# Attention with a gated feed-forward: small tables spread by TensorE, edge rows asked for earlier, half of the tokens in reverse order

## The chip, the cores and the metric

The kernel runs on all 8 cores of one Trainium2 chip (two dies of four cores). Each core computes one of the 8 batch entries and exchanges nothing with the others. The metric is the time of the slowest core in device microseconds.

## The reference

```python
x = L0_attn_x                       # (8, 1024, 512) float32, one batch entry per core
xn = _layernorm(x, axis=-1)
# attention: 32 query heads, 8 key/value heads, head size 16
q = rope((xn @ wq).reshape(b, s, 32, 16)); k = rope((xn @ wk).reshape(b, s, 8, 16)); v = xn @ wv
scores = einsum("bhqd,bhkd->bhqk", q, repeat(k, 4)) / 16 ** 0.5
scores = where(tril, scores, -inf)
s = softmax(scores) @ repeat(v, 4) @ wo
g = silu(einsum("bsi,oi->bso", xn, weight * scale_weight[:, None]) + bias)
return x + s * g
```

Here `rope` turns even and odd elements of a head by an angle that depends on the position of the token, and `tril` keeps keys up to the query's own position.

## The kernel before, in words

**Stages.** Tokens are rows in tiles of 128 (`NT` = 8); four tiles are one half (`HALF` = 512 columns). The order of TensorE is written out ahead, in `ORDER` = `PROLOGUE` + one list per slot + `TAIL`. The other engines have lists of their own (`DVE_SIDE`, `ACT_SIDE`, `POOL_SIDE`, `SP_SIDE` by slot, and the lists at the start of each engine's function). Engines meet through semaphores alone.

**Prologue.** Each x tile is normalised by VectorE and transposed by TensorE (`("T", t)`) into `xn_T`. Then come the projections, in chunks `("C", job, c)`: E and O are the even and odd elements of the queries of half of the heads, K and V the keys and values, F the feed-forward. `WARM` puts matmuls that nobody reads in front of some operations. VectorE turns the q tile of E and O and the K tile by the tables `cos_sin` and `cos_sin_k` (128 partitions, loaded whole), straight from PSUM (`rope_banks`). Each turned value is split into three bf16 parts, stored to DRAM and loaded again, stacked, as `k_stack` and `q_stack` (96 rows of data). Rows 96 to 127 of both stacks are *edge rows* (`KEDGE`, `QEDGE`): constants with which one matmul makes a triangle.

**Steps.** There are 16 steps, one for each key/value head (4 query heads) and half: step s has head s % 8 and the queries of half s // 8. A step goes through its key tiles, one per slot: 4 tiles in the first half, 8 in the second. In slot z TensorE does `ST` (scores, transposed: four strips of 32 keys side by side, queries in the columns), ScalarE does exp of each of the 4 heads into `probs`, GpSimd masks the 128 columns of the diagonal block, and TensorE does `PV` (the weighted sum with a column of ones) for the tile of two slots before (`LAG`). Only the queries from the tile's own position on are computed, so the four diagonal tiles of a step have 512, 384, 256 and 128 columns.

**Maxima.** Softmax subtracts a maximum for each query that is found ahead: units `A` of the next step compute the same scores in query-major form (`UNITS`, with the edge rows for the triangle), VectorE takes the maximum of each unit (L964), GpSimd splits it into three bf16 parts, `M` transposes them, VectorE copies them to `m_rows`, and SP loads them into `q_stack` in four DMAs (L640), which the first `ST` of the step waits for.

**Masks.** A diagonal tile has columns skipped strip by strip. So that the four strips of the array get equal work, odd tiles hold their strips of keys in turned order. Even tiles are masked by `affine_select` (L1289), turned ones by a product of their bits with a table `keep` (L1286).

**Queues.** The SP queue issues nearly all DMAs in order. After the K parts' first loads (`KFIRST`) stand the bias (`BIAS`, 128 partitions wide), `KEEP` and the remaining edge rows. VectorE waits for the bias at `Y` 0 (L1051), which frees the bank of F 0. The last step's sums are copied in two groups (`GROUPS`), and the tail does the last product with `wo` and the output.

Of the kernel before, what the change touches and what calls it, by code (L numbers as in the profile page):

```python
# [24 lines left out]
I32 = mybir.dt.int32  # L25
ALU = mybir.AluOpType
# [3 lines left out]
CORES, S, D = 8, 1024, 512  # L30
P = 128
BANK = 512
# [24 lines left out]
QUADS = [(s, kt) for s in range(STEPS) for kt in range(HT * (s // KV + 1))]  # L57
# [21 lines left out]
EDGES = ((0, 4), (15, 1), (8, 1), (14, 1), (9, 1), (6, 2), (13, 1), (10, 1), (4, 2), (12, 1), (11, 1))  # L79


def units(s):


    edges = [(block, count, (block + count) * STRIP, s // KV * HALF, True) for block, count in EDGES]
    below = [(block, 1, BANK, 0, False) for block in range(BLOCKS)] if s >= KV else []
    return woven(below, edges) if below else edges
# [30 lines left out]
WARM = {("T", 0): 38, ("C", ("E", 0, 0), 0): 9}  # L118
# [220 lines left out]
def build(nc, x, wqk, wv, wo, wf, wscale, wbias, rope_q, rope_k, edge_q, edge_k, kept, out):  # L339
    with ExitStack() as ctx:  # L340
# [30 lines left out]
        keep = sb("keep", [P, P], I32)  # L371
# [24 lines left out]
        o_t = xn  # L396

# [45 lines left out]
        block = ctx.enter_context(nc.Block())  # L443

# [62 lines left out]

        def rope_step(eng, queue, m, step, mine):
# [3 lines left out]
            if step == 0:  # L512
                eng.wait_ge(table_loaded[1 if m % 3 == 0 else 0], 16 * (m // 3 + 1))
# [17 lines left out]
        def rope_banks(eng, m, step):  # L531
# [7 lines left out]
            if step == 0:  # L539
                eng.wait_ge(table_loaded[0 if i else 1], 16 * (hf + 1))  # L540
# [41 lines left out]
        def transfer(eng, name):  # L582

            kind, n = name[0], name[1]
            if kind == "STORE":
# [63 lines left out]
            elif kind == "TABLE":  # L649
# [729 lines left out]
```

## Time and profile before

| | |
|---|---|
| median of 3 runs | 324.96 us (323.01 to 325.49) |
| the profiled execution | 325.04 us |
| its longest span (core 5) | 323.3 us; the others 318.7 to 322.2 |
| TensorE, matmul busy | 304.3 us, 94% |
| VectorE busy | 244.1 us, 76% |
| ScalarE busy | 196.2 us, 61% |
| GpSimd busy | 147.3 us, 46% |
| chain that ended last | TensorE 69%, VectorE 11%, DMA 7%, ScalarE 5%, GpSimd 1% |
| DMA | 24.35 MB, of it 10.76 MB in the first 60 us |

The span runs from a core's first to its last instruction. The shares of busy time are averages over the prologue (to about 55 us), the steps, and the tail; a matmul counts as busy while any strip of the array works. The profile shows the slowest core unless another is named.

### The profile page before, as it was taken

How to read it: one execution, taken by the hardware profiler on the slowest of the kernel's cores; microseconds unless marked ns; L12 is line 12 of the kernel's file. 1: busy time of each engine (PE TensorE's matmuls, PEld its weight loads, DVE VectorE, ACT ScalarE, POOL GpSimd, SP SyncE). 2: the span in 40 equal slices, each digit the busy share in tenths (PEclk: the TensorE clock that was granted, in tenths of full speed). 3: DMA queues.
4: the chain of work that ended last, by engine and by line, in shares of the span. 5: the costliest groups of instructions: out<-in, count | busy, mean ns of one | idle time of the engine just before them, and what ended most of it. 6: DMA issues, size and time to landing. Idle time of an engine off the chain costs nothing.

```text
span 323.3 us, 13853 instructions; the slowest of 8 cores (318.7 to 323.3 us)
## 1 busy us (share of the span) xinstructions
PE 304.3 (94%) x6063; PEld 182.4 (56%) x6063; DVE 244.1 (76%) x457; ACT 196.2 (61%) x436; POOL 147.3 (46%) x200
## 2 busy tenths in 40 slices
PE   6799978999999999999989999999999999999983
PEld 6775433666646776655646455566565556644540
DVE  3668967657897878999998868869989998722144
ACT  2114022827477568666785765767869788898940
POOL 5110969375767898642423224325133232415353
PEclk9799999799999999999999999999999999999998
DMA  7994694834203440730302003012020200000003
GB/s 165 256 318 105 137 194 111 200 73 113 55 16 76 126 98 4 193 107 5 83 4 55 2 4 117 5 35 86 4 54 3 56 4 4 4 4 0 4 0 133
DMA packets 17650, 24.35 MB, mean 75 GB/s; under 512 B 5310, under 2 KB 11446, under 8 KB 17462
## 3 DMA queue, kind: packets, MB, share of 16 engines
q1 hardware_dynamic: 16630, 22.28, 26.9%
q10 hardware_dynamic: 960, 1.18, 1.2%
q8 instruction: 48, 0.79, 1.0%
q14 instruction: 12, 0.10, 0.1%
HBM read 17.23 MB, written 6.03 MB: 72 GB/s over the span
## 4 chain that ended last, share of the span: by engine, by line
PE 69%; DVE 11%; DMA 7%; ACT 5%; issue 3%; SPq 3%; POOL 1%; DVEq 0%; ACTq 0%
PE st L899 17%; PE o_ps L933 15%; PE pp L746 14%; PE pp L852 13%; DVE mp L964 6%; ACT probs L1197 4%; PE pp L752 3%; DMA bias_bc<-bias 2%; DMA w_qk<-wqk 2%; PE pp L880 2%; DMA k_parts<-parts 2%; PE pp L795 2%; PE pp L861 1%; SPq L640 1%; PE pp L783 1%
## 5 line engine op out<-in xcount | busy, mean ns | idle before, releaser
L1197 ACT ACTIVATE probs<-st 128x512 f32<-128x512 f32 (+3 forms) x384 | 167.5, 496 | 72.7 <-PE st L899 70.9
L964 DVE TENSOR_REDUCE mp<-pp 128x1 f32<-128x512 f32 (+10 forms) x297 | 172.3, 624 | 27.8 <-PE pp L861 18.0
L899 PE MATMUL st<-q_stack,k_stack 99*32 99x512 bf16 (+15 forms) x1536 | 132.3, 313 | 3.6 <-ACT probs L1197 1.8
L852 PE MATMUL pp<-k_stack,q_stack 96*32 96x512 bf16 (+15 forms) x1432 | 114.6, 313 | 1.7 <-DVE mp L964 1.4
L899 PEld LDWEIGHTS st<-q_stack,k_stack 99*32 99x32 bf16 x1536 | 55.7, 96 | 43.3 <-ACT probs L1197 21.0
L933 PE MATMUL o_ps<-probs,v_ones 128*32 128x512 f32 (+3 forms) x704 | 77.6, 483 | 0.3 <-issue 0.3
L852 PEld LDWEIGHTS pp<-k_stack,q_stack 96*32 96x32 bf16 x1432 | 52.0, 95 | 39.5 <-issue 18.2
L1286 POOL TENSOR_TENSOR probs<-probs,keep 128x512 int32<-128x512 int32 x32 | 41.4, 1293 | 36.1 <-ACT probs L1197 36.1
L861 PE MATMUL pp<-k_stack,q_stack 128*32 128x32 bf16 (+1 forms) x980 | 48.2, 186 | 0.1
L1289 POOL TENSOR_SCALAR_AFFINE_SELECT probs<-probs 128x512 f32<-128x512 f32 x32 | 20.3, 634 | 55.9 <-ACT probs L1197 55.8
L861 PEld LDWEIGHTS pp<-k_stack,q_stack 128*32 128x32 bf16 x980 | 34.5, 97 | 14.4 <-issue 9.9
L746 PE MATMUL pp<-w_f,xn_T 128*32 128x512 f32 x256 | 32.9, 594 | 1.9 <-DVE y_f L1051 1.9
L746 PE MATMUL pp<-w_o,a_T 128*32 128x512 f32 x256 | 33.6, 593 | 0.2 <-DVE gate L1068 0.2
L933 PEld LDWEIGHTS o_ps<-probs,v_ones 128*32 128x32 f32 x704 | 25.3, 110 | 5.0 <-issue 1.2
L752 PE MATMUL pp<-xn_T,w_qk 128*128 128x128 f32 (+1 forms) x80 | 16.2, 360 | 2.5 <-DMA w_qk<-wqk 2.5
L746 PE MATMUL pp<-xn_T,w_qk 128*32 128x512 f32 x128 | 17.2, 593 | 0.0
L1155 ACT CAST parts<-ev 128x1024 bf16<-128x1024 f32 (+1 forms) x12 | 10.6, 900 | 10.8 <-DVE ev L563 9.0
L485 POOL TENSOR_TENSOR a_pair<-xn,r_sum 128x256 f32<-128x256 f32 x15 | 9.3, 619 | 13.8 <-DVE r_sum L1029 13.8
L1068 DVE SCALAR_TENSOR_TENSOR y_f<-pp,gate 128x512 f32<-128x512 f32 x3 | 2.1, 691 | 17.5 <-PE pp L746 17.5
L752 PEld LDWEIGHTS pp<-xn_T,w_qk 128*128 128x128 f32 x80 | 11.6, 211 | 6.4 <-issue 6.4
L1022 DVE STREAM_TRANSPOSE xn<-o_sb 128x512 f32<-128x512 f32 (+1 forms) x17 | 11.4, 670 | 4.9 <-ACT o_sb L1172 4.9
L1221 POOL CAST m_parts<-m_both 128x16 bf16<-128x16 f32 x8 | 1.9, 237 | 27.5 <-DVE m_both L969 27.5
(86 smaller groups left out, 265.6 us busy)
## 6 DMA issues: line engine op xcount, KB each, us to landing
q_stack<-q_parts SPq DMA_DIRECT2D x15, 192.0 KB, 3.5
q_parts<-parts SPq DMA_DIRECT2D x9, 256.0 KB, 2.8
x_t<-x SPq DMA_DIRECT2D x8, 256.0 KB, 7.5
out<-x_t SPq DMA_DIRECT2D x8, 256.0 KB, 2.2
q_stack<-q_parts SPq DMA_DIRECT2D x15, 128.0 KB, 3.3
w_qk<-wqk SPq DMA_DIRECT2D x5, 256.0 KB, 9.8
cos_sin<-rope_q SPq DMA_DIRECT2D x2, 512.0 KB, 6.7
w_f<-wf SPq DMA_DIRECT2D x1, 1024.0 KB, 12.5
```

The costliest lines, as they stand in the source:

```text
L746: mm = nc.tensor.matmul(to[rows, :], stationary[:, rows], moving, start=start, stop=stop)
L752: return nc.tensor.matmul(to, stationary, moving, start=start, stop=stop)
L852: mm = nc.tensor.matmul(to[rows, 0:own], q_stack[0:DATA_ROWS, n % QBUF, mine], k_stack[0:DATA_ROWS, first // HALF, g, 0:own], start=True, ...
L861: mm = nc.tensor.matmul(to[rows, own:width], q_stack[:, n % QBUF, mine], k_stack[:, first // HALF, g, None, own:own + STRIP].to_broadcast( ...
L899: mm = nc.tensor.matmul(st[rows, unit % ST_BANKS, skip:n], k_stack[0:ROWS, kt // HT, s % KV, keys_of_strip(kt, j)], q_stack[0:ROWS, s % QB ...
L933: mm = nc.tensor.matmul(o_ps[32 * h:32 * h + 32, first:first + n], v_ones[:, kt, s % KV, :], probs[:, z % PBUF, h, 0:n], start=(kt == 0), ...
L964: nc.vector.tensor_reduce(mp[:, n % 2, 0 if edge else 1, block:block + count], got[:, 0:count * width].rearrange("p (b k) -> p b k", b=cou ...
L1022: nc.vector.transpose(o_t[:, n % 2, cols], o_sb[:, n % 2, cols]).then_inc(o_turned, 1)
L1155: nc.scalar.copy(parts[:, n % 2, part, :, cols], ev[:, n % 2, :, cols]).then_inc(part_copied[n], 1)
L1197: nc.scalar.activation(probs[:, z % PBUF, h, 0:n], st[:, unit % ST_BANKS, 0:n], ACT.Exp).then_inc(exp_done, 1)
L1286: nc.gpsimd.tensor_tensor(bits, bits, keep[:, None, :].to_broadcast([P, R, P]), ALU.mult).then_inc(masked, 1)
L1289: nc.gpsimd.affine_select(out=probs[:, z % PBUF, :, 0:P], in_=probs[:, z % PBUF, :, 0:P], pattern=[[0, R], [1, P]], compare_op=ALU.is_ge, ...
```

## The change

1. **Small tables.** `scale` and `bias` come as one row (`lines`, 1 x 1152, with 128 ones), the first half's rotation tables as 8 rows (`angles`, 8 x 1216, with two 0/1 matrices). Both are issued first on ScalarE's queue. TensorE multiplies them with the ones or the 0/1 matrix, which writes every row to its partitions in PSUM, and ScalarE copies the result to where the loaded tables stood. Four such products stand before the first transposition, four small ones (for `cos_sin_k`) behind it. The first `WARM` count goes from 38 to 8.
2. **Edge rows.** All early `KEDGE` and `QEDGE` DMAs stand together before the first `STORE`; the four broadcast loads of scale, bias and tables and `KEEP` are gone.
3. **Token order.** In each half the last 256 tokens are laid in reverse order, in x, tables and output (on the host). Their key tiles (`reversed_tile`) have their queries at the front of the upper 256 columns, so that every mask is an `affine_select`, and no tile is turned over. `k_stack` holds its two halves swapped, so that the keys of each query block are still one run. The key tiles of a step are taken in the order 0, 3, 1, 2 (last step 0, 1, 3, 2), with 512, 256, 384, 128 columns.

```diff
+LEAD = HT // 2
+def reversed_tile(kt):
+    return kt % HT >= LEAD
+def key_tiles(s):
+    own = (0, 1, 3, 2) if s == STEPS - 1 else (0, 3, 1, 2)
+    return list(range(HT * (s // KV))) + [HT * (s // KV) + u for u in own]
-QUADS = [(s, kt) for s in range(STEPS) for kt in range(HT * (s // KV + 1))]
+QUADS = [(s, kt) for s in range(STEPS) for kt in key_tiles(s)]
@@
-    first = max(kt * P - s // KV * HALF, 0)
-    return first, HALF - first
+    u = kt % HT
+    first, last = (LEAD * P, (u + 1) * P) if reversed_tile(kt) else (u * P, HALF)
+    return first, last - first
@@
-EDGES = ((0, 4), (15, 1), (8, 1), (14, 1), (9, 1), (6, 2), (13, 1), (10, 1), (4, 2), (12, 1), (11, 1))
+EDGES = ((0, 4), (8, 1), (15, 1), (9, 1), (14, 1), (6, 2), (10, 1), (13, 1), (4, 2), (11, 1), (12, 1))
@@
-WARM = {("T", 0): 38, ("C", ("E", 0, 0), 0): 9}
+WARM = {("T", 0): 8, ("C", ("E", 0, 0), 0): 9}
+SPREAD = {("T", 0): ("scale", "bias", "cos", "sin"), ("C", ("E", 0, 0), 0): ("cos_sin_k",)}
@@
-            sp.dma_start(cos_sin[:, :, :], rope_q[0]).then_inc(table_loaded[0], 16)
             load_tile(4)
-            sp.dma_start(cos_sin_k[:, :, :], rope_k[0]).then_inc(table_loaded[1], 16)
@@
-            sp.dma_start(scale_bc[:, :], wscale.rearrange("(a n) -> a n", a=1).to_broadcast([P, D])).then_inc(
-                wf_loaded, 16)
@@
+            def spread_over(name):
+                if name in ("scale", "bias"):
+                    at = 0 if name == "scale" else D
+                    pe.wait_ge(lines_loaded, 16)
+                    mm = whole(spread_bank(name), few_lines[:, 2 * D:2 * D + P], few_lines[:, at:at + D], True, True)
+                else:
+                    pe.wait_ge(angles_loaded, 16)
...
+            act.dma_start(few_lines, lines).then_inc(lines_loaded, 16)
+            act.dma_start(few_angles, angles).then_inc(angles_loaded, 16)
+            for name in SPREAD["T", 0]:
+                copy_spread(name)
+            side(("T", 0))
+            copy_spread("cos_sin_k")
@@
-                    if turned_over(QUADS[z][1]):
-                        bits = probs[:, z % PBUF, :, 0:P].bitcast(I32)
-                        nc.gpsimd.tensor_tensor(bits, bits, keep[:, None, :].to_broadcast([P, R, P]),
-                                                ALU.mult).then_inc(masked, 1)
+                    own, key = (slice(n - P, n), 1) if reversed_tile(QUADS[z][1]) else (slice(0, P), -1)
+                    nc.gpsimd.affine_select(out=probs[:, z % PBUF, :, own], in_=probs[:, z % PBUF, :, own],
+                                            pattern=[[0, R], [-key, P]], compare_op=ALU.is_ge, fill=0.0,
+                                            base=0, channel_multiplier=key).then_inc(masked, 1)
```

TensorE from its first instruction to the first chunk of E, before (`o_ps<-ident` are warm-ups, `pp<-ident,xn` the transposition):

```order
L943 MATMUL o_ps<-ident 128x128 [waits consts]
L943 MATMUL o_ps<-ident 128x128 x37
L880 MATMUL pp<-ident,xn 128x128 [waits normed]
L880 MATMUL pp<-ident,xn 128x128 x3
L943 MATMUL o_ps<-ident 128x128 x9
L752 MATMUL pp<-xn_T,w_qk 128x128 [waits w_qk_loaded0,turned_copied]
```

and the same place in the changed kernel (`st<-probs` and `o_ps<-probs` are the products that spread; the loaded rows lie in the space of `probs`):

```order
L997 MATMUL o_ps<-ident 128x128 [waits consts]
L997 MATMUL o_ps<-ident 128x128 x7
L782 MATMUL st<-probs 128x512 [waits lines_loaded] x2
L782 MATMUL st<-probs 128x512 [waits angles_loaded]
L782 MATMUL o_ps<-probs 128x512 [waits angles_loaded]
L910 MATMUL pp<-ident,xn 128x128 [waits normed]
L910 MATMUL pp<-ident,xn 128x128 x3
L986 MATMUL st<-probs 64x256 [waits spread_copied,angles_loaded]
L986 MATMUL st<-probs 64x256 x3
L997 MATMUL st<-ident 128x128 x9
L782 MATMUL pp<-xn_T,w_qk 128x128 [waits w_qk_loaded0,turned_copied]
```

Four large and four small products now stand between the first warm-ups and the first chunk of E, and 30 warm-ups are gone.

The SP queue behind the first loads of K, before:

```order
L614 DMA k_stack<-k_parts 48x1x1024 [waits stored0_2,stored0_1,stored0_0]
L660 DMA bias_bc<-bias 128x512
L658 DMA keep<-kept 128x128
L663 DMA q_stack<-edge_q 32x4x512
L633 DMA q_stack<-q_parts 48x1x2048 [waits stored1_0]
```

and, in the changed kernel, the queue from the load of `w_f` to the first store of K:

```order
L744 DMA w_f<-wf 128x2048
L690 DMA k_stack<-edge_k 32x2x512
L702 DMA q_stack<-edge_q 32x4x512 x2
L690 DMA k_stack<-edge_k 32x14x512
L702 DMA q_stack<-edge_q 32x4x512 x3
L643 DMA k_parts<-parts 64x2x256 [waits part_copied0]
```

The edge rows have moved ahead of the stores; the bias and `keep` are gone from the place behind the loads of K.

ScalarE in the first step, before (`probs<-st` is exp):

```order
L1197 ACTIVATE probs<-st 128x384 [waits st_full] x4
L1197 ACTIVATE probs<-st 128x256 [waits st_full] x4
L1197 ACTIVATE probs<-st 128x128 [waits st_full,pv_done]
L1197 ACTIVATE probs<-st 128x128 [waits st_full] x3
L1197 ACTIVATE probs<-st 128x512 [waits st_full,pv_done]
```

and in the changed kernel:

```order
L1275 ACTIVATE probs<-st 128x256 [waits st_full] x4
L1275 ACTIVATE probs<-st 128x384 [waits st_full] x4
L1275 ACTIVATE probs<-st 128x128 [waits st_full,pv_done]
L1275 ACTIVATE probs<-st 128x128 [waits st_full] x3
L1275 ACTIVATE probs<-st 128x512 [waits st_full,pv_done]
```

The tiles with 384 and 256 columns have changed places.

## Rows read from the trace of the kernel before

**Rows 1.** Spans of cores: us from first to last instruction, mean granted TensorE clock.
```profile
core 0: 320.3 us, clock 0.998
...
core 5: 323.3 us, clock 0.985
```

**Rows 2.** Chain that ended last, core 5, in order of time: start us, us, what.
```profile
2.65 7.08 DMA w_qk<-wqk
...
36.31 7.14 DMA bias_bc<-bias
...
43.47 0.69 DVE y_f L1051
...
309.64 0.64 POOL probs L1289
...
311.48 1.28 POOL probs L1286
```

**Rows 3.** Timeline of core 5, first 12 us: start us, us, engine, line, operation.
```profile
2.10 4.23 PE L943 MATMUL o_ps<-ident 128*128 128x128 bf16 x38 [2.10 <-POOL ident L1263]
...
3.53 0.69 DVE L990 BATCH_NORM_STATS2 stats<-x_t 128x6 f32<-128x512 f32 x1 [3.53 <-DMA x_t<-x]
...
6.14 0.75 PE L880 MATMUL pp<-ident,xn 128*128 128x128 f32 x4
...
9.87 2.05 PE L752 MATMUL pp<-xn_T,w_qk 128*128 128x128 f32 x8 [2.48 <-DMA w_qk<-wqk]
```

**Rows 4.** Timeline of core 0, engine PE, up to the first M.
```profile
2.11 3.56 PE L943 MATMUL o_ps<-ident 128*128 128x128 bf16 x38 [2.11 <-POOL ident L1263]
...
9.87 1.13 PE L752 MATMUL pp<-xn_T,w_qk 128*128 128x128 f32 x8 [2.22 <-DMA w_qk<-wqk]
...
18.62 3.66 PE L795 MATMUL pp<-xn_T,w_qk 128*32 128x256 f32 x64
...
22.21 7.13 PE L752 MATMUL pp<-xn_T,w_qk 128*128 128x512 f32 x16
...
48.88 0.23 PE L872 MATMUL pp<-ident,m_parts 128*32 128x128 bf16 x2 [0.22 <-POOL m_parts L1227]
```

**Rows 5.** Core 5, window: busy PE, PEld, DVE, ACT, POOL, granted clock, DMA share, GB/s.
```profile
58.00:60.00 2.00, 2.00 (x18) 1.20 (x17) 0.99 (x3) 1.24 (x3) 0.10 (x1) 0.50 1.22 158
```

**Rows 6.** Timeline of core 5, engine PE: first K projection and first M.
```profile
20.11 3.66 PE L795 MATMUL pp<-xn_T,w_qk 128*32 128x256 f32 x64
...
50.98 0.23 PE L872 MATMUL pp<-ident,m_parts 128*32 128x128 bf16 x2 [0.21 <-POOL m_parts L1227]
```

**Rows 7.** Waits, core 5: engine, line, waited for, us in total, times, longest.
```profile
PEld st L899 <- ACT probs L1197: 21.0, 60, 1.4
...
PE pp L746 <- DVE y_f L1051: 1.9, 1, 1.9
```

**Rows 8.** First and last copy of sums by ScalarE; first two core 5, then core 0.
```profile
78.26 0.59 ACT L1172 COPY o_sb<-o_ps 128x512 f32<-128x512 f32 x1
...
313.30 0.37 ACT L1172 COPY o_sb<-pp 128x256 f32<-128x256 f32 x1 [2.06 <-PE pp L928]
...
74.55 0.59 ACT L1172 COPY o_sb<-o_ps 128x512 f32<-128x512 f32 x1
...
309.77 0.37 ACT L1172 COPY o_sb<-pp 128x256 f32<-128x256 f32 x1 [2.05 <-PE pp L928]
```

**Rows 9.** Groups by form, core 5: busy us, mean ns of one, idle before.
```profile
L964 DVE TENSOR_REDUCE mp<-pp 128x1 f32<-128x512 f32 x143 | 94.9, 679 | 10.9 <-PE pp L852 8.9 <-PE pp L861 1.5
...
L861 PE MATMUL pp<-k_stack,q_stack 128*32 128x32 bf16 x676 | 41.3, 180 | 0.0
...
L852 PE MATMUL pp<-k_stack,q_stack 96*32 96x32 bf16 x60 | 3.4, 180 | 0.0
```

**Rows 10.** Timeline of core 5, issues of the SP queue.
```profile
11.95 0.46 SPq L663 DMA_DIRECT2D q_stack<-edge_q  x1
...
27.02 4.24 SPq L599 DMA_DIRECT2D k_parts<-parts  x6
```

More of the change, by code:

```diff
@@ L443, in build, with spread_bank @@
         block = ctx.enter_context(nc.Block())
+        def spread_bank(name):
+            return {"scale": st[:, 0, :], "bias": st[:, 1, :], "cos": st[:, 2, :], "sin": o_ps[:, :],
+                    "cos_sin_k": st[:, 0, :]}[name]
         def wait_read(eng, piece):
@@ L843, in small @@
                         to = bank_of(op)[:, i * width:(i + 1) * width]
[L844 removed]
+                        start, own, last = keys_of_block(block + i) if edge else (0, width, None)
                         turn = in_turn([width] * R)
@@ L862, in small @@
                                 to[rows, own:width], q_stack[:, n % QBUF, mine],
-                                k_stack[:, first // HALF, g, None, own:own + STRIP].to_broadcast([P, times, STRIP]),
+                                k_stack[:, first // HALF, g, None, last:last + STRIP].to_broadcast([P, times, STRIP]),
                                 start=True, stop=True)
@@ L1313, in edge_tables, with placed @@
         row += 1
-    return [np.ascontiguousarray(np.tile(a, (1, BANK // STRIP)).astype(mybir.dt.np(mybir.dt.bfloat16))) for a in (q, k)]
-def kept_of_turned_tile():
+    q, k = (np.tile(a, (1, BANK // STRIP // 2)) for a in (q, k))
+    both = np.concatenate([q, q[:, ::-1]], 1), np.concatenate([k[:, ::-1], k], 1)
+    return [np.ascontiguousarray(a.astype(mybir.dt.np(mybir.dt.bfloat16))) for a in both]
+def placed():
     import numpy as np
-    place = np.arange(P)
-    key = (P // STRIP - 1 - place // STRIP) * STRIP + place % STRIP
-    return np.ascontiguousarray((place[None, :] >= key[:, None]).astype(np.int32))
+    half = np.concatenate([np.arange(HALF // 2), np.arange(HALF - 1, HALF // 2 - 1, -1)])
+    return np.concatenate([half, HALF + half])
 _WEIGHTS = ["L0_attn_wq", "L0_attn_wk", "L0_attn_wv", "L0_attn_wo", "L0_ffn_weight", "L0_ffn_scale_weight",
@@ L1354, in laid_out @@
     wo_rows = wo.reshape(NC, 2, R, HD, D).transpose(0, 2, 1, 3, 4).reshape(NC, P, D)
-    laid = {"wqk": np.concatenate([q_tiles, k_tile]), "wv": wv, "wo": wo_rows, "wf": wf.T, "scale": scale, "bias": bias}
+    laid = {"wqk": np.concatenate([q_tiles, k_tile]), "wv": wv, "wo": wo_rows, "wf": wf.T,
+            "lines": np.concatenate([scale, bias, np.ones(P, np.float32)])[None, :]}
     return {name: np.ascontiguousarray(a) for name, a in laid.items()}
```

151 lines of the change are left out of this document (99 added, 52 removed).

## The prediction

> **What bounds the kernel now.** Read the spans first: core 5 ends at 323.3 us, core 0 at 320.3, all on the same program [rows 1]. The profiled execution took 325.04 us, 1.74 more than its longest span and next to the median of 324.96, so I sum against 323.3 and add 1.74.
>
> Then the chain that ended last [rows 2]. It begins with a DMA, w_qk, issued at 2.65 and landing 7.08 later; it has a second DMA at 36.31, the bias, 7.14 long, with VectorE's y_f behind it; near the end two masks of GpSimd, 0.64 and 1.28 us. In between it is nearly all TensorE.
>
> The timelines tell what the first DMA costs. On core 5 the warm-up and the first transposition are over at 6.9, and the first chunk of E waits until 9.87 and takes 2.05 for eight records [rows 3]; on core 0 it starts at the same 9.87 and takes 1.13 [rows 4]. That is TensorE at 1.2 GHz against 2.4: core 5's clock fell while it was idle. Core 0 reaches the K projection at 18.62 and M at 48.88 [rows 4], core 5 at 20.11 and 50.98 [rows 6]. Core 5 shows the low level a second time after M (granted 0.50 at 58 to 60) [rows 5]. The waits of core 5 name the other loss: 1.9 us in which TensorE waits for y_f, which waits for the bias [rows 7].
>
> From the first to the last copy of sums both cores take the same: 313.30 - 78.26 = 235.04 and 309.77 - 74.55 = 235.22 [rows 8]. So the long middle has one pace, and what is won or lost before 75 us goes one for one to the end. That is the key to the sum.
>
> **The change part by part.**
> *The start on TensorE.* Thirty warm-up matmuls go; in front of the first transposition (T, 0) come four f32 matmuls of 512 columns and, behind it, four of 256 columns with 64 output rows. Eight 128x512 f32 matmuls take 7.13 us [rows 4], 0.89 each at 2.4 GHz, so 1.78 at 1.2. TensorE works in order, so all of this stands ahead of the first chunk of E. When can it start? The first warm-up starts at 2.10 and eight last 8 x 0.107 = 0.9 (38 in 4.23 less a tail) [rows 3]: 3.0. The rows are small and issued at about 0.8 on ScalarE's queue. No row shows so small a load at the start; the nearest is the first x tile, 256 KB, used at 3.53 [rows 3]. I take 3.2 for the first matmul; bounds 2.9 and 5.0. The clock: core 5's 38 ran wholly at the low level until 6.3, core 0's took 3.56, so its last ones were fast from about 4.6 [rows 3, 4]. With the gap at 3.0 I take the later, 6.2. Low until then does 3.0/1.78 = 1.7 matmuls, the other 2.3 take 2.05: done at 8.3. Then (T, 0) 0.65. The four small ones: 256 columns are half of 0.89, two halves side by side, so 2 x 0.45 = 0.9, as far as four strips side by side in K (32 matmuls in 3.66 [rows 4]) allow; 1.8 if not. Nine warm-ups 0.5. The first chunk of E can start at 8.3 + 0.65 + 0.9 + 0.4 = 10.2. On ScalarE the copy of sin (0.59, as a copy of 512 columns in [rows 8]) and that of (T, 0) end at about 9.8, just inside. w_qk is there at 9.7 [rows 2], so **the spreads take the place of the DMA wait**: 0.3 later than now, but TensorE has not been idle and starts at 2.4 GHz. E to K takes 18.62 - 9.87 = 8.75 then [rows 4]: K at 18.95, against 20.11 on core 5. Gain 1.2 there; it could be 0.3 more, and 1.8 less if the lines land at 5.0.
>
> The price of a matmul with 1 or 8 rows of weights is in no row; the nearest are 128 and 96 rows with 32 columns, 180 ns both [rows 9], so I let rows be free and columns cost.
> The Trainium skill, "TensorE: Matmul & The Clock Gate", Part 2, says the same of weight loads: columns set the time, the number of rows does not matter; by it the four spreads cost 3.6 to 7.1 us, and were time to go by rows they would be nearly free and the first chunk of E would wait for w_qk as now, K at 18.6.
>
> On the landing of the rows, the trace has the first x tile in use at 3.53, although four x loads are queued at once [rows 3].
> The Trainium skill, "DMA: Bandwidth & Descriptors", Queues, rings and completion order, has each DMA engine take turns between the rings of SP and ScalarE, by which the small rows need not wait behind the megabyte of x; behind it they would be the late case above.
>
> *Bias.* Its DMA goes; the wait of 1.9 us goes with it [rows 7]. What is late next for y_f is the maximum of unit 0 of A, ahead of it on VectorE, 0.68 [rows 9], which hides nothing new. K to M on core 5 is 30.87, less 1.9 is 29.0; core 0 has 30.26 [rows 4] with a shorter wait of the same kind. So M at 18.95 + 29.0 = 47.95.
>
> *Edge rows early.* Five DMAs (KEDGE 1, QEDGE 1 to 4) leave the crowded time behind the first K loads and stand ahead of the first stores of K. SP's queue is idle from 12.4 to 27.0 [rows 10], so their issue is hidden. As bytes they replace about as many (1.0 MB of tables, scale and bias against 0.96 MB). If they still run at 27, the stores of K wait; the last store of K is issued at about 30.6, which leaves slack. I take 0, bounds -0.5 and +1.0. The tables of the second half and the M rows keep their places.
>
> *ScalarE.* Five copies of 0.59 and two issues at the start, where it is idle (its next work after (T, 0) is (T, 1)); only the sin copy stands near the path.
>
> *Masks.* Half of the 64 masks go from about 1.28 to 0.64 us [rows 2]. In the middle TensorE does not wait for them. At the end the last one is on the chain: gain 0.64.
>
> *Order of key tiles.* 512, 384, 256, 128 columns becomes 512, 256, 384, 128 in 15 of 16 steps, the last keeps 384 in second place. Units of A, their widths and their number are the same. Each slot holds the scores of one tile and the weighing of the tile two before, so the sums of columns in a step of the first half go from 768, 512, 768, 512 to 896, 384, 896, 384. Total work is the same; I take 0, bounds in the rivals.
>
> **Sum.** Core 0 goes from M to its end in 320.3 - 48.88 = 271.4. 47.95 + 271.4 - 0.64 = 318.7 for a core without bad luck. The slowest of eight carries some: core 5 lost 27.3 - 25.7 = 1.6 between M and its first copy of sums, with the low clock [rows 5, 8], but it came after two idle stretches, one of which is gone. I take 1.0. Span 319.7, time **321.4**.
>
> **The rivals.**
> *A, the clock stays low over the spreads* (slower than before). The matmuls with 1 and 8 rows might not lift it, and the stall for the lines breaks the run that lifted it so far. Then four at 1.78 end at 10.3, (T, 0) 11.3, small ones 13.1, warm-ups 14.1; E starts 4.2 later than now and first runs low too, which cost core 5 1.5 up to K (20.11 against 18.62): K at 24.35, M at 53.35, the end at 324.1, and with 1.0 and 1.74 it is 326.9. It decides from a spread's end later than about 10.5. Half of it (the clock rises late, at 9) gives K at 20.35 and 322.8. For it: core 5's 38 all ran low. Against: continuous work did lift core 0.
> *B, the uneven slots cost.* 128 columns in four passes are 0.89/4 = 0.22 us. Two long slots in each of 15 steps are 6.6 us if VectorE, fed evenly by units of A, loses all of it; half gives 324.7, all 328.0. Against: four banks of units, 0.68 each [rows 9], bridge 0.22.
> *C, the new order helps.* Weight loads of scores wait 21.0 us for ScalarE [rows 7]. The slot that also holds the copy of sums now has 256 columns, not 384. If a tenth comes back: 319.3.
> *D, the start is no gain* (lines late at 5.0): K at 20.75, 323.2.
>
> **Chances.** Forecast 0.57, A 0.10, B 0.12, C 0.11, D 0.10. The range, 318.5 to 325.0, takes in C, D, the half of B and the late rise of A. A measurement of this kernel tells a change from none at about 1%, 3.25 us: under 321.7 is faster. The forecast lies astride that line, C below it: faster 0.48, same 0.46, slower 0.06.
>
> **What would show it.** Right: E's first chunk near 10.2 and 1.1 us long on every core; K near 19; no wait for y_f; M near 48 on all cores; first to last copy of sums 235; one mask of 0.64 at the end. Wrong: spreads of 1.78 up to 10, E after 11; the middle longer than 235 by a us or more; a wait of A for k_stack near 39.

## The result and the profile after

The changed kernel takes 330.9 us (median of four), the kernel before 324.8 (median of four): ratio 1.0169, 95% interval [1.0136, 1.0202]. It is 1.7% slower; the forecast was 321.4 us, and its range ended at 325.0. Timed a second time beside other kernels the ratio was 1.0138 [1.0075, 1.0200]. In some executions of any of these kernels cores of one die or of both run at a lower granted clock (one of the four of the changed kernel, 348.3 us), and all ratios, intervals and profiles leave these slow executions out.

The profiled execution took 331.23 us. The spans of its cores, against [rows 1]:

```profile
core 0: 324.2 us, clock 0.998
core 1: 324.4 us, clock 0.997
core 2: 329.3 us, clock 0.986
...
core 5: 327.0 us, clock 0.994
core 6: 327.6 us, clock 0.990
```

All eight are longer than their counterparts, by 2.9 to 10.5 us, so the loss has a part that is common to all and a part that is one core's own.

The common part stands at the start. Timeline of TensorE on core 0, where [rows 4] had E at 9.87 and K at 18.62 (columns: start, duration, engine, line, operation, count):

```profile
2.10 1.03 PE L997 MATMUL o_ps<-ident 128*128 128x128 bf16 x8 [2.10 <-POOL ident L1341]
3.06 5.48 PE L782 MATMUL st<-probs 1*128 1x512 f32 x6
8.35 1.91 PE L782 MATMUL o_ps<-probs 8*128 8x512 f32 x2
10.19 1.13 PE L910 MATMUL pp<-ident,xn 128*128 128x128 f32 x4
11.24 1.97 PE L986 MATMUL st<-probs 8*64 8x256 f32 x8
13.15 1.14 PE L997 MATMUL st<-ident 128*128 128x128 bf16 x9
14.08 1.99 PE L782 MATMUL pp<-xn_T,w_qk 128*128 128x128 f32 x8
...
23.66 3.66 PE L823 MATMUL pp<-xn_T,w_qk 128*32 128x256 f32 x64
```

The rows of scale and bias are there in time: the first spread follows the warm-ups without a wait, at 3.06. But four spreads need from 3.06 to 10.19, 1.78 us each, which is 1.2 GHz. TensorE is never idle from 2.10 on and still not fast at 14.08: the first chunk of E takes 1.99 us, against 1.13 in [rows 4]. E starts at 14.1 on all eight cores, 4.2 to 5.6 later than before, and K at 23.7 to 25.1 (before 18.0 to 20.1).

The part of one core's own is a wait. From the chain that ended last on core 2 (start, duration, what):

```profile
23.96 3.63 PE pp L823 x64
...
31.89 1.57 ACT parts L1219 x2
33.93 3.02 ACTq L677
37.08 4.92 DMA q_parts<-parts
42.02 4.04 DMA q_stack<-q_parts
46.82 1.32 PE pp L776 x8
```

And from the waits of TensorE there (line, waited for, us in total, times, longest):

```profile
PE st L891 <- DMA q_stack<-q_parts: 3.0, 1, 3.0
```

TensorE no longer waits for the bias (y_f, 1.9 us in [rows 7]), but on core 2 it waits 3.0 us for the queries of step 0, because ScalarE's issue of their first load takes 3.02 us (0.66 on core 0 before), and its clock then falls. Window 47 to 50 us of core 2 (busy time of each engine, granted clock 0.52, DMA share, GB/s):

```profile
47.00:50.00 3.00, 3.00 (x32) 1.03 (x28) 2.23 (x4) 1.57 (x2) 1.64 (x3) 0.52 0.77 131
```

SyncE's issues of the six K stores are slow on this core too, 6.13 us where [rows 10] had 4.24:

```profile
30.80 6.13 SPq L643 DMA_DIRECT2D k_parts<-parts  x6
```

M starts at 57.5 on core 2, at 52.5 to 54.9 on the other seven.

The middle is nearly as long as before. Copies of sums on core 0 of the changed kernel, those of steps 6 and 7 and the last step's two:

```profile
152.37 0.58 ACT L1236 COPY o_sb<-o_ps 128x512 f32<-128x512 f32 x1
162.38 0.59 ACT L1236 COPY o_sb<-o_ps 128x512 f32<-128x512 f32 x1
312.14 0.37 ACT L1236 COPY o_sb<-o_ps 128x256 f32<-128x256 f32 x1
313.94 0.37 ACT L1236 COPY o_sb<-pp 128x256 f32<-128x256 f32 x1 [1.43 <-PE pp L961]
```

And of the kernel before:

```profile
148.81 0.58 ACT L1172 COPY o_sb<-o_ps 128x512 f32<-128x512 f32 x1
158.33 0.59 ACT L1172 COPY o_sb<-o_ps 128x512 f32<-128x512 f32 x1
307.36 0.37 ACT L1172 COPY o_sb<-o_ps 128x256 f32<-128x256 f32 x1
```

Step 6 to 7 takes 10.01 us, before 9.52; the last two copies are 1.80 apart, before 2.41 (the later of them is in [rows 8]). The first copy on core 0 starts at 77.5, so from first to last it is 236.4 us, against 235.2 in [rows 8]: the steps lose more than the end wins. The masks of the tail are 0.63 us each now (core 2), where [rows 2] had one of 1.28:

```profile
317.08 0.63 POOL L1362 TENSOR_SCALAR_AFFINE_SELECT probs<-probs 128x512 f32<-128x512 f32 x1 [1.25 <-ACT probs L1275]
```

### The profile page after: what moved, and what is told of

It reads as the page before. It is cut to its first block, busy times and chain, and to the rows that moved or that the text cites. A ratio compares the mean times of both kernels' runs of the same rounds, so it can differ in the third digit from the quotient of the medians.

```text
span 329.3 us, 13828 instructions; the slowest of 8 cores (324.2 to 329.3 us)
## 1 busy us (share of the span) xinstructions
PE 312.0 (95%) x6049; PEld 182.2 (55%) x6049; DVE 241.4 (73%) x457; ACT 199.7 (61%) x441; POOL 126.2 (38%) x200
## 3 DMA queue, kind: packets, MB, share of 16 engines
q1 hardware_dynamic: 15910, 20.91, 24.2%
## 4 chain that ended last, share of the span: by engine, by line
PE 76%; DVE 8%; ACT 5%; DMA 4%; issue 2%; SPq 1%; POOL 1%; ACTq 1%; DVEq 0%; POOLq 0%
PE pp L776 17%; PE st L933 17%; PE o_ps L966 16%; PE pp L882 13%; DVE mp L1027 4%; ACT probs L1275 4%; PE pp L782 2%; PE pp L910 2%; PE st L782 2%; PE pp L891 2%; DMA q_parts<-parts 1%; PE pp L823 1%; SPq L684 1%; DMA q_stack<-q_parts 1%; DMA q_stack<-m_rows 1%
## 5 line engine op out<-in xcount | busy, mean ns | idle before, releaser
L1027 DVE TENSOR_REDUCE mp<-pp 128x1 f32<-128x512 f32 (+10 forms) x297 | 172.4, 625 | 31.3 <-PE pp L891 19.8
L933 PE MATMUL st<-q_stack,k_stack 99*32 99x512 bf16 (+14 forms) x1536 | 131.7, 313 | 4.7 <-ACT probs L1275 2.3
L882 PE MATMUL pp<-k_stack,q_stack 96*32 96x512 bf16 (+15 forms) x1432 | 113.0, 313 | 1.9 <-DVE mp L1027 1.6
L1362 POOL TENSOR_SCALAR_AFFINE_SELECT probs<-probs 128x512 f32<-128x512 f32 x64 | 41.1, 642 | 104.3 <-ACT probs L1275 104.1
L933 PEld LDWEIGHTS st<-q_stack,k_stack 99*32 99x32 bf16 x1536 | 55.8, 96 | 43.7 <-ACT probs L1275 20.5
L966 PE MATMUL o_ps<-probs,v_ones 128*32 128x512 f32 (+3 forms) x704 | 76.2, 483 | 0.0
L882 PEld LDWEIGHTS pp<-k_stack,q_stack 96*32 96x32 bf16 x1432 | 51.1, 96 | 40.1 <-issue 18.1
L891 PE MATMUL pp<-k_stack,q_stack 128*32 128x32 bf16 (+1 forms) x980 | 47.2, 187 | 0.0
L891 PEld LDWEIGHTS pp<-k_stack,q_stack 128*32 128x32 bf16 x980 | 33.7, 98 | 15.3 <-issue 10.8
L776 PE MATMUL pp<-w_f,xn_T 128*32 128x512 f32 x256 | 34.9, 615 | 0.2 <-DVE mp L1027 0.2
L966 PEld LDWEIGHTS o_ps<-probs,v_ones 128*32 128x32 f32 x704 | 24.4, 109 | 4.7
L1219 ACT CAST parts<-ev 128x1024 bf16<-128x1024 f32 (+1 forms) x12 | 10.6, 899 | 10.1 <-DVE ev L607 9.0
L1132 DVE SCALAR_TENSOR_TENSOR y_f<-pp,gate 128x512 f32<-128x512 f32 x3 | 2.1, 692 | 17.6 <-PE pp L776 17.6
L782 PEld LDWEIGHTS pp<-xn_T,w_qk 128*128 128x128 f32 x80 | 11.3, 206 | 3.8 <-issue 3.8
L1228 ACT ACTIVATE gate<-y_f 128x512 f32<-128x512 f32 x8 | 5.0, 628 | 12.5 <-DVE y_f L1115 12.5
```

The costliest lines, as they stand in the source:

```text
L776: mm = nc.tensor.matmul(to[rows, :], stationary[:, rows], moving, start=start, stop=stop)
L782: return nc.tensor.matmul(to, stationary, moving, start=start, stop=stop)
L882: mm = nc.tensor.matmul(to[rows, 0:own], q_stack[0:DATA_ROWS, n % QBUF, mine], k_stack[0:DATA_ROWS, first // HALF, g, start:start + own], ...
L891: mm = nc.tensor.matmul(to[rows, own:width], q_stack[:, n % QBUF, mine], k_stack[:, first // HALF, g, None, last:last + STRIP].to_broadcas ...
L933: mm = nc.tensor.matmul(st[rows, unit % ST_BANKS, a[j]:b[j]], k_stack[0:ROWS, kt // HT, s % KV, keys_of_strip(kt, j)], q_stack[0:ROWS, s % ...
L966: mm = nc.tensor.matmul(o_ps[32 * h:32 * h + 32, first:first + n], v_ones[:, kt, s % KV, :], probs[:, z % PBUF, h, 0:n], start=(kt == 0), ...
```

## The experiments

Sixteen runs of fourteen kernels: 13 is the changed kernel again, 14 the kernel of 8 again and 16 that of 12 again. The table gives the ratio to the kernel before, timed beside it, and from the profile of one execution the means over the eight cores (least to greatest in brackets) of the start of K, of the time from K to the first unit of A, of M to the end, and the longest span; all in us.

| kernel | ratio, 95% interval | K starts | K to A 0 | M to end | longest span |
|---|---|---|---|---|---|
| before | 1 | 19.3 (18.0-20.1) | 19.4 | 272.0 | 323.3 |
| changed | 1.0169 [1.0136, 1.0202] | 24.3 (23.7-25.1) | 20.5 (19.3-22.5) | 271.4 | 329.3 |
| changed, again | 1.0138 [1.0075, 1.0200] | 24.7 (24.1-25.2) | 19.8 (19.3-20.6) | 270.8 | 325.7 |
| 1 tables as before | 1.0171 [1.0133, 1.0209] | 19.1 (18.4-20.1) | 25.5 (23.6-28.6) | 271.3 | 330.5 |
| 2 and old edges | 1.0042 [1.0000, 1.0085] | 18.9 (18.3-19.9) | 20.0 (19.3-23.4) | 272.6 | 323.9 |
| 3 spreads, old edges | 1.0127 [1.0087, 1.0167] | 24.6 (23.7-26.2) | 20.1 (19.3-20.8) | 271.0 | 326.9 |
| 4 warm 38 | 1.0142 [1.0097, 1.0188] | 26.2 (23.7-28.0) | 19.3 | 270.8 | 328.6 |
| 5 before, one row | one execution | 22.1 (21.4-22.8) | 19.9 | 271.5 | 326.3 |
| 6 before, 128 rows | one execution | 18.5 (18.2-18.8) | 19.8 | 271.5 | 324.3 |
| 7 spreads, 128 rows | 1.0101 [1.0064, 1.0137] | 24.0 (23.3-25.1) | 19.6 | 271.8 | 326.4 |
| 8 tile order | one execution | 24.2 (23.7-24.9) | 20.4 (19.3-23.1) | 269.8 | 327.5 |
| 9 before, early edges | 1.0239 [1.0193, 1.0284] | 18.7 (18.0-19.5) | 24.5 (22.7-27.9) | 271.4 | 328.9 |
| 10 combined | 1.0038 [1.0008, 1.0068] | 23.6 (22.6-24.8) | 19.8 (19.3-21.6) | 270.2 | 325.5 |
| 11 masks, reversal | 1.0004 [0.9969, 1.0039] | 18.3 (17.6-19.6) | 19.3 | 269.8 | 320.8 |
| 12 bias in gap | 0.9948 [0.9912, 0.9984] | 18.4 (18.0-19.3) | 20.5 (19.3-22.4) | 269.5 | 321.4 |
| 16 bias in gap, again | 0.9951 [0.9917, 0.9984] | 18.7 (17.8-19.8) | 20.3 (19.4-21.4) | 270.0 | 320.0 |
| 14 tile order, again | 1.0097 [1.0056, 1.0138] | 24.0 (23.8-24.8) | 20.0 (19.3-21.1) | 269.2 | 324.1 |
| 15 bias at 23 | 0.9989 [0.9962, 1.0016] | 18.6 (17.9-20.0) | 21.2 (19.3-24.4) | 270.1 | 324.0 |

**The clock.** The cleanest pair puts four matmuls of 512 columns, whose result nobody reads, into the kernel before:

```diff
-WARM = {("T", 0): 38, ...
+WARM = {("T", 0): 8, ...
+                if op == ("T", 0):
+                    for _ in range(4):
+                        nc.tensor.matmul(o_ps[:, :], ident[0:1, :], ident[0:1, None, :].to_broadcast([1, 4, P]),
+                                         start=True, stop=True)
```

and, in the second, `ident[0:P, ...]` in the place of `ident[0:1, ...]`.

> The kernel before, with 8 warm-up matmuls in place of 38 and behind them four float32 matmuls of one row of weights and 512 columns, the shape of the spread of the scale, on the identity that is there already; nothing waits for their result. Theory (matmuls with few rows don't lift the clock): all four take 1.71 us, and E starts at 12 to 12.5 us at half pace, its first chunk taking 1.7 to 2 us; K at about 22.5. Rival (what holds the clock down is not the rows but the kind or the length of the work): the same as in the run with 128 rows.

> As the run with one row, but the four matmuls contract over 128 rows of the identity; columns, type and count are the same. Theory: the clock rises after the first two or so, the last ones take 0.86 us, E starts at 9.9 to 10.5 us at full pace and K at 18.6 to 20. Rival: as with one row, E at 12 to 12.5 at half pace.

Core 4, TensorE's timeline, with one row:

```profile
3.06 7.19 PE L946 MATMUL o_ps<-ident 1*128 1x512 f32 x8
...
12.07 2.02 PE L752 MATMUL pp<-xn_T,w_qk 128*128 128x128 f32 x8
...
22.78 1.50 PE L795 MATMUL pp<-xn_T,w_qk 128*32 128x256 f32 x24
```

The same with 128 rows:

```profile
2.93 5.58 PE L946 MATMUL o_ps<-ident 128*128 128x512 f32 x8
...
9.66 1.16 PE L752 MATMUL pp<-xn_T,w_qk 128*128 128x128 f32 x8 [0.17 <-ACT xn_T L1163]
...
18.44 3.66 PE L795 MATMUL pp<-xn_T,w_qk 128*32 128x256 f32 x64
```

Same columns, type and count; with one row the clock doesn't rise, E starts at 12.1 on all cores and K at 22.1 in the mean, with 128 rows at 9.7 and 18.5. Each run is a single execution, but its eight cores agree (E at 12.1, and at 9.3 to 10.0). So the rows are the cause, and their price is 3.6 us at K (22.1 - 18.5), of which 2.9 reach the mean of the spans (324.4 against 321.5), since an earlier K waits longer for the bias (K to M 31.5 against 30.8). The rival, kind or length of the work, is out. These 3.6 us are not the whole 5.0 by which K is late in the changed kernel, which has the small products besides.

Nor do few rows keep a clock that is up. One edit to the changed kernel, `WARM = {("T", 0): 38, ...`:

> The changed kernel with one edit: 38 warm-up matmuls ahead of the spreads, as before, in place of 8. The clock is then up when the spreads begin, at 6.5 us. If the raised clock holds over matmuls with 1 or 8 rows, each spread takes 0.86 us, E starts at 11.7 us at full pace and K at 20.5 to 21.5: about 327.5 us. If such matmuls also let it fall, the spreads go back to 1.71 us each, E starts at 14 to 16 and K at 24 to 26: 331 to 333 us.

Core 1, windows 6 to 9 and 9 to 16 us, the granted clock third from the end:

```profile
6.00:9.00 3.00, 3.00 (x11) 1.40 (x8) 2.38 (x8) 1.20 (x3) 1.28 (x2) 1.00 0.83 255
9.00:16.00 7.00, 7.00 (x32) 4.40 (x31) 1.98 (x6) 2.32 (x4) 1.33 (x2) 0.52 0.99 325
```

The spreads in its timeline:

```profile
6.10 2.84 PE L782 MATMUL st<-probs 1*128 1x512 f32 x6
8.78 1.42 PE L782 MATMUL o_ps<-probs 8*128 8x512 f32 x2
10.13 1.13 PE L910 MATMUL pp<-ident,xn 128*128 128x128 f32 x4
```

The first spreads run at 2.4 GHz (0.9 us each), then the granted clock falls to half while TensorE is busy without a gap: 0.52 from 9 to 16. On cores 0, 3, 5 and 7 the clock did not rise in the warm-ups, all spreads ran slow and E starts at 17.3. The second of the two expected outcomes is the one that came, though not to the number: 330.1 us for 331 to 333, E later than 16 on those four cores and K up to 28.0.

The other way round, spreads over 128 rows in the changed kernel, behind 18 warm-ups in place of 8: VectorE clears the two tiles first, and the rows are issued behind it.

```diff
-        few_lines = probs[0:1, 0].rearrange("p h n -> p (h n)")[:, 0:2 * D + P]
+        few_lines = probs[:, 0].rearrange("p h n -> p (h n)")[:, 0:2 * D + P]
+            act.wait_ge(zeroed, 1)
+            act.dma_start(few_lines[0:1], lines).then_inc(lines_loaded, 16)
```

> The changed kernel; VectorE first clears the two tiles that the rows land in over all 128 partitions (two memsets), and the five spreads contract over 128 rows, all but 1 or 8 of them zero; 18 warm-up matmuls instead of 8 cover the memsets. Bytes, columns and count of the spreads stay. Theory (few rows don't lift the clock): it rises at 5 to 7 us, the last spreads take 0.86 us, E starts at 10 to 11.5 us at full pace and K at 19 to 20.5, 4 us earlier than in the changed kernel; the time is 326 to 327 us. Rival (the spreads as such hold the start up, whatever their rows): K stays at 23.7 to 25 and the time at 330 to 331.

E's first chunk now takes 1.11 us on all eight cores, as expected, but it starts at 14.5 to 16.4 and K at 23.3 to 25.1: a miss. Core 0 shows why:

```profile
6.74 3.78 PE L783 MATMUL st<-probs 128*128 128x512 f32 x4 [2.54 <-DMA probs<-lines]
10.68 1.38 PE L783 MATMUL st<-probs 128*128 128x512 f32 x2 [0.16 <-DMA probs<-angles]
```

The clock rises within the third spread, but the rows, issued 1.4 and 2.1 us later, are in use 3.7 us later (6.74 against 3.06; 4.98 to 7.68 over the cores), and the angles only at 10.68. It takes 328.2 us, 1.0101, where 326 to 327 was expected. Here the small transfers were early only when issued at 0.8 and 1.4, and not at 2.2 and 3.4, behind four loads of x. No run has both the early rows and the raised clock, so how much of the late start the clock alone would give back in the changed kernel is not shown.

**Tables and edge rows.** The changed kernel with tables, scale and bias loaded by SyncE and 38 warm-ups, and the same with the edge rows at their old places too:

```diff
+            sp.dma_start(cos_sin[:, :, :], rope_q[0]).then_inc(table_loaded[0], 16)
+            sp.dma_start(cos_sin_k[:, :, :], rope_k[0]).then_inc(table_loaded[1], 16)
+            sp.dma_start(scale_bc[:, :], wscale...
+            sp.dma_start(bias_bc[:, :], wbias...
```

```diff
-  ("QEDGE", 0), ("QEDGE", 1), ("KEDGE", 1), ("QEDGE", 2), ("QEDGE", 3), ("QEDGE", 4), ("STORE", 0, 0)
+  ("QEDGE", 0), ("STORE", 0, 0)
```

> The changed kernel, with scale, bias and the first rotation tables loaded by SyncE over all 128 partitions again (bias right behind scale, not behind the K loads) and 38 warm-up matmuls; its edge-row order, masks, token order and tile order stay. Theory: the loss is made at the start, by spreads with 1 or 8 rows of weights that leave TensorE at its 1.2 GHz pace, so here E starts at about 9.9 us and K at 18.5 to 20.1, 4 to 5 us earlier than in the changed kernel; with no wait for the bias, M 0 comes 28.8 us behind K and the time is about 322.5 us, under the kernel before. Second cause, apart from the first: the edge rows asked for early let SyncE run ahead and its loads of step 1 slow down the load of Q for step 0, so that on one or two cores M 0 comes 1 to 4 us later than K + 28.8 (time about 324). Rival: the loss comes from masks, order of tiles or tokens; then this kernel stays near 330 us although K starts early.

> As the run with the tables loaded by SyncE, and the edge rows too are asked for where the kernel before does it, one set ahead of each load of Q. Theory of the edge rows: K to M 0 is 28.8 to 29 us on all cores, SyncE's six K stores take 4.2 us again (5.3 to 6.5 in the changed kernel), ScalarE's first issue of Q for step 0 takes 0.6 us (3.0 on core 2 of the changed kernel); time 322 us. Rival: the late arrival of Q for step 0 comes from the late start alone, then both kernels with tables loaded by SyncE agree within 0.5 us in K to M 0 and in time.

K starts at 19 in both, as expected, and E's clock is up before. But the first is no faster than the changed kernel: A 0 comes 25.5 us behind K in place of 19.4. The theory of the edge rows had 324 us for it; it was 331.8, and 327.1 without the early edge rows, so they cost 4.2 us here (1.0171 less 1.0042). The mechanism was right and its size far too small. The second kernel, too, missed the 322 us expected of it by 5; it has the tile order of the changed kernel and one core with A 0 at 23.4 behind K. Both kernels also have the bias behind scale in the same stream, which the next one has not. The kernel before with that edit alone says it most plainly:

> The kernel before with one edit: all edge rows are asked for ahead of the K stores, as in the changed kernel. Theory: their transfers lengthen the stream of loads at the start, which ends at 24.6 us in the kernel before, to 29 us or more; the K and Q stores that are issued at 23 to 29 us land behind them, A 0 starts 1 to 3 us later than K + 19.3, and the time is 327 to 328 us. Rival (early edge rows ride in idle time of the queues, as the prediction had it): A 0 and M 0 stay where they are and the time is 325 us.

332.3 us, 2.4% slower, and A 0 5.1 us later behind K, where 1 to 3 were expected. Core 2, its chain:

```profile
22.12 1.05 ACT parts L1155
23.20 10.11 DMA q_parts<-parts
33.33 0.66 ACTq L633
34.12 4.50 DMA q_parts<-parts
38.64 7.78 DMA q_stack<-q_parts
```

And its wait ahead of A 0:

```profile
PE st L861 <- DMA q_stack<-q_parts: 8.4, 1, 8.4
```

The first Q store is issued at 23.20 and lands 10.11 us later. Window 24 to 28 us of core 2, the share of the DMA engines next to last:

```profile
24.00:28.00 4.00, 4.00 (x10) 1.71 (x9) 3.18 (x6) 1.81 (x3) 0.00 (x0) 1.00 1.05 189
```

The same window in the kernel before:

```profile
24.00:28.00 4.00, 4.00 (x10) 1.71 (x9) 3.06 (x5) 2.18 (x3) 0.00 (x0) 1.00 0.25 56
```

Full (1.05) where they had been a quarter busy: the edge rows lengthen the stream of loads of the start into the time of the Q and K stores. In the kernel before, the same store took 4.0 us.

Bytes don't tell this price. Core 2 of the changed kernel, ahead of the stretch that the early edge rows fill, and in it:

```profile
15.00:20.00 5.00, 5.00 (x40) 5.00 (x39) 2.31 (x6) 1.06 (x2) 0.06 (x1) 1.00 1.06 300
20.00:24.00 4.00, 4.00 (x40) 3.88 (x42) 1.62 (x5) 0.12 (x1) 1.03 (x2) 1.00 1.08 175
```

The engines are as full as before and move 175 GB/s in place of 300 (175 to 201 on the eight cores from 20 to 24 us). With the edge rows at their old places (run 3) the engines are idle in that window, share 0.01 to 0.04.

In the changed kernel, with its late start, the same early edge rows hardly matter:

> The changed kernel with one edit: the edge rows are asked for where the kernel before does it. Theory: K stays at 23.7 to 25.1 us (the clock cause is untouched), K to M 0 returns to 28.8 to 29.5 us on all cores, so 0.5 to 1.5 us is gained in the slowest core: 329.5 us. Rival (the late start makes Q for step 0 late): K to M 0 still spreads from 28.8 to 33, time 331.

1.0127 against 1.0169 and 1.0138, with intervals that overlap. There the first Q store is issued at 28.3 on core 2; the DMA engines are 0.43 busy in the 4 us before and 0.19 in the 4 us from 28: **the late start covers the price of the early edge rows**. Undo one, and the other shows. The rest of the waits, which the old places of the edge rows did not remove (K to A 0 up to 20.8), is not explained by them.

**Order and masks.** One edit, `own = (0, 1, 3, 2)` in every step:

> The changed kernel with one edit: the four diagonal tiles of every step go through in the widths 512, 384, 256, 128, as in the kernel before and as the last step does anyway, not 512, 256, 384, 128. Theory: the wider stretch between the sums copies of steps 6 and 7 (10.0 us against 9.5) and of steps 7 to 14 (136.9 against 136.2) comes from the tile order; both go back and the time falls by 1.2 us to about 330. Rival: it comes from the masks or from the reversed tiles, and both stay at 10.0 and 136.9.

> The changed kernel once more, beside the others: 1.7% above the kernel before, K at 23.7 to 25 us, and A 0 at 43 to 46.

> The changed kernel with the tile widths 512, 384, 256, 128 in every step, timed beside the changed kernel itself. Its profile had the two stretches 0.5 us each shorter (10.0 to 9.5 and 136.9 to 136.4), so it should be 1.0 us under the changed kernel.

Step 6 to 7 takes 9.50 us again on core 0:

```profile
152.53 0.57 ACT L1236 COPY o_sb<-o_ps 128x512 f32<-128x512 f32 x1
162.03 0.59 ACT L1236 COPY o_sb<-o_ps 128x512 f32<-128x512 f32 x1
```

From the copy of step 7 to that of step 14 it is 136.3 us, 136.9 in the changed kernel and 136.2 before. M to the end falls from 271.4 and 270.8 to 269.8 and 269.2, 1.6 us, so the order 512, 256, 384, 128 cost about that; timed side by side it is 328.9 against 327.2 us, with intervals that overlap. What remains of the change when start, bias and edge rows are as before:

> What is left of the change when the tables, the bias and the edge rows are loaded by SyncE where the kernel before loads them (38 warm-ups, no spreads) and the tile widths are 512, 384, 256, 128 in every step: the reversed tokens and the masks by affine_select remain, and the load of the mask table is gone. Theory: K and M 0 as in the kernel before, the way from the last sums copies to the end 11.1 us against 12.4, nothing else: 323.5 to 324 us, 0.3 to 0.5% under the kernel before. Rival: the reversal costs as much in the first half as it gives at the end, 325 us.

M to the end 269.8, before 272.0, with the longest span 2.5 us shorter in the one profile (an execution of 323.0 us, 2 under the kernel's median); but the timed runs show no difference (1.0004 [0.9969, 1.0039]), less than expected. The spans tell where the gain stays. Over the executions that the ratio uses (10, and 26 of the kernel before) the mean of all spans falls by 1.2 us, 318.6 against 319.8, and the longest span of an execution by 0.3, 322.4 against 322.7. The metric is the slowest core, and that one can be a core that waits for the bias: 2.5, 1.9 and 1.0 us on three cores of this profile.

**Towards a better kernel.**

> The changed kernel with spreads over 128 rows, the edge rows asked for where the kernel before does it, and the tile widths 512, 384, 256, 128 in every step. Theory: K at 19 to 20.5 us, K to M 0 28.8 to 29.5 us, sums copies 7 to 14 in 136.2 us: 322 to 324 us, 1 to 3 us under the kernel before. Rival (a wait for Q of step 0 returns once K is early): M 0 at 50 to 53 us on some core and 325 to 328 us.

K came no earlier than 22.6, for the reason of the run with 128 rows, so the rest gained and the start didn't: 326.6 us for the 322 to 324 expected. Then the bias ahead of the last K load, and one step further, at 23 us:

```diff
-  ("KFIRST", 0, (1,)), ("KFIRST", 0, (0,)), ("BIAS", 0), ("QEDGE", 1), ("QLOAD", 1), ...
+  ("KFIRST", 0, (1,)), ("BIAS", 0), ("KFIRST", 0, (0,)), ("QEDGE", 1), ("QLOAD", 1), ...
```

> As the run with masks and reversal alone, but the bias is asked for ahead of the last K load, for whose stored data SyncE waits 3 us anyway, instead of behind it. Theory: the bias lands at 36 to 38 us instead of 41 to 43, the wait for it (1.5 to 2 us on some cores) is gone, M 0 comes 28.8 us behind K: 322 us, 1% under the kernel before. Rival: its 256 KB delay the load of Q for step 0, A 0 starts 1 us or more later, and nothing is gained.

> As the run with the bias in SyncE's gap, but the bias is asked for when ScalarE has copied the first part of Q (about 23 us), ahead of the K stores: the stream of loads of the start ends at 24.6 us, and from 24 to 28 us the DMA engines are a third busy. Theory (the bias costs only where it rides beside the K and Q loads that A 0 waits for): it lands at 27 to 28 us, A 0 starts 19.3 us behind K on all cores, and the time is 321.5 to 322.5 us, 0.7 to 1% under the kernel before. Rival: it delays the first Q store and with it Q for step 0, A 0 starts 1 to 2 us late on most cores, and the time is 324 us or more.

> The kernel with the bias in SyncE's gap once more, beside the other: 0.5% under the kernel before, A 0 19.3 to 22.4 us behind K.

The bias in SyncE's gap gives the only kernel that is faster than the one before, 323.3 us, 0.9948 [0.9912, 0.9984], half of what was expected, and the same again. The wait for y_f is gone on all cores, but A 0 moves back by 1.0 to 1.2 us in the mean, and K to M is no shorter (30.4 and 29.8, run 11 29.8). So the mean of all spans is as in run 11, 318.3 against 318.6, and what falls is the longest one, 321.0 against 322.4: the worst waits are shorter. The two kernels' intervals overlap, so this step from 11 to 12 is likely and not shown. On core 7 the K load behind the bias is on the chain:

```profile
29.27 5.03 DMA k_parts<-parts
34.37 5.89 DMA k_stack<-k_parts
40.73 1.36 PE pp L780 x8
```

So theory and rival were both half right. At 23 us the rival came true: the bias delays the first Q store (8.1 us to its landing on core 5, against 4.0 in the kernel before), A 0 is up to 24.4 us behind K, and nothing is left of the gain, 325.6 us. Neither place was free for 256 KB.

## Why the prediction was wrong, step by step

- **The 9.8 us** by which the profiled execution (331.23) missed 321.4, by the terms of the forecast and the means of the cores: K 5.3 late, K to M 1.2 too long, M to the end 0.6, the slowest core 2.4 more above the mean than the 1.0 allowed, and 0.2 outside the span. More than half is the start.
- **Where the key was, right in the main.** What is lost before the first sums goes to the end: changed less before in the mean of the eight spans is 5.1 us, and K starts 5.0 later. First to last copy is 236.4 and not 235, its own sign of a wrong middle, for which see the tile order.
- **Lines land by 3.2: right** (no wait at 3.06). The Trainium skill, "DMA: Bandwidth & Descriptors", Queues, rings and completion order, has the DMA engines take turns between the two rings. The trace agrees for rows that are issued first, at 0.8; issued at 2.2 and 3.4, the same rows were in use only from 4.98 to 7.68 and the angles from about 10.6 (run 7), so turns alone did not make them quick.
- **"The clock: ... I take the later, 6.2": the step that failed.** It took the rises that [rows 3, 4] show at 4.6 and about 6.2, both behind nothing but warm-ups with 128 rows, for a rise after continuous work of any kind. With 1 and 8 rows the clock did not rise at 6.2, but only when chunks of E with 128 rows had been running: the second of them, at 16.36 on core 0, takes 1.06. E came 3.9 us behind the forecast (14.1 for 10.2) and K 4.7 to 6.2 (23.7 to 25.1 for 18.95); in the pair, whose extra work is the same four matmuls without the small ones, rows alone make 2.4 us at E and 3.6 at K.
- The Trainium skill, "TensorE: Matmul & The Clock Gate", Part 1, has the gate follow how busy the engine has recently been. Measured here, an engine that is busy without a gap from 2.1 to 14.1 us stays at 1.2 GHz when its matmuls have few rows: being busy was not enough here, and the measurement decides. The Trainium skill, the same page, Part 2, has the time of a weight load go by its columns, whatever the rows. Weight loads are not timed apart here; of the matmuls the trace says the same: at 1.2 GHz 512 columns take 1.8 us with one row (7.13 us for four spreads) and with 128 (3.78 us for two in run 7, a tail included). The forecast took what is free in time as free in the clock.
- **Rival A was the course**, with a chance of 0.10. Its working was near: T 0 at 10.3 (measured 10.2), small ones from 11.3 (11.2), warm-ups 13.1 (13.2), E 14.1 (14.1), K 24.35 (23.7 to 25.1), M 53.35 (52.5 to 54.9, core 2 57.5). It gave 326.9, since it knew nothing of core 2's stall and of 1.6 us for the tile order. "Continuous work did lift core 0" was the argument against it; that work had 128 rows.
- **Small spreads side by side, 0.9 at 2.4 GHz: near.** They take 1.91 us at half pace (11.24 to 13.15) and 1.0 at full pace in run 7.
- **Bias, 1.9: the wait is gone, the gain half of it.** Core 5's K to M went from 30.9 to 29.9, since A 0 came 1.1 later behind K than before (20.4 for 19.3); the floor without a wait is 28.8 in both kernels. Only three cores of the kernel before had that wait, so the mean gains at most 0.7 (29.5 less 28.8).
- **Edge rows early, 0 (-0.5 to +1.0): wrong by itself.** "SP's queue is idle" is true of the issue; the cost lies in the transfers, which run until 28 on core 2 in place of 24.6 us, though "as bytes they replace about as many" (175 GB/s for 300 above). The price is 4 to 7 us in kernels with an early start and the tables in the stream, 0.4 to 1.4 by the ratios in the changed one. With K at 19 as forecast the first Q store would have been issued at about 23, into a stream that runs to 28; what that costs without the tables in it no run has.
- **Masks, 0.64 at the end: near for the masks, too small for the end.** The last two copies of sums moved 0.6 together, and M to the end gains 1.7 to 2.2 with both masks and reversal (269.8 in run 11, 271.4 to 272.0 in the four profiles with the old masks); how much of that is the masks was not tried apart. In the timed runs none of it shows (1.0004).
- **Tile order, 0: wrong**, +1.6 by M to the end. Rival B had the direction, at a quarter of its full price (6.6). Rival C's gain did not come: the weight loads of the scores wait 20.5 us for ScalarE (core 2), before 21.0, where C had a tenth less.
- **Bad luck 1.0: too small.** Core 2 lost 3.0 in a wait and ran low behind it. Why its issues took 3.0 and 2.5 us while the DMA engines were 0.55 busy (34 to 37 us) is open. A 0 comes 1 to 5 us late on one core or another in the profiles of runs 3, 12 and 15 as well.
- **Slips of the working** that change nothing: the nine warm-ups stand with 0.5 and enter the sum with 0.4, and a chain called nearly all TensorE is 69% TensorE by its own table.

## What to carry to other kernels

Before small products are put in the place of warm-up matmuls, ask of each whether it keeps the clock: here matmuls that fill 1 or 8 rows of the array cost the time of their columns and left TensorE at half speed for what followed, so warm with full rows right up to the first real work and put few-row products where nothing hangs on the clock. A DMA that is moved to an idle queue is not free because its issue is: look at the share of the DMA engines, and at which store is issued within the next microseconds behind the lengthened stream. Two faults can cover each other, so undo them one at a time and together. And where the slowest core is the metric, a gain in the mean of the cores need not show in the time.

## What the runs showed of the hardware that was not expected

- TensorE busy without a gap for 12 us (2.1 to 14.1), of which some 9 us are matmuls of 1 and 8 rows, stayed at 1.2 GHz on all eight cores; and matmuls of 1 and 8 rows let a raised clock fall (granted 0.52 from 9 to 16 us in run 4) though the engine was never idle.
- The granted clock reads 1.00 at the start while matmuls run at half pace. Core 0 of the changed kernel, window 8 to 14 us:

```profile
8.00:14.00 6.00, 6.00 (x24) 2.67 (x23) 2.27 (x7) 2.35 (x4) 1.33 (x2) 1.00 1.02 306
```

  There the duration of a known matmul tells the clock, not that column.
- The issue of a DMA, 0.4 to 0.7 us as a rule, took 3.0 on ScalarE's queue and 2.5 on SyncE's at the same time (core 2 of the changed kernel, 34 to 37 us). SyncE's last three issues of early edge rows took 6.0 us together (core 2 of run 9, from 13.76).
- DMA engines that were full (share 1.06 and 1.08) moved 300 GB/s from 15 to 20 us and 175 from 20 to 24, a stretch in which they are idle without the early edge rows (core 2 of the changed kernel; run 3).
